# Moving the normalisation of x from ScalarE to VectorE, in a reordered attention round

### What does this kernel compute?

```python
x = x + _L0_xattn_ref(_layernorm(x, axis=-1), ctx_768, Wq, Wk, Wv, Wout, bout)
x = x + _L0_ffn_ref(_layernorm(x, axis=-1), Wr, rb, W1, W2, W3, Ws1, Ws2, Ws3)
...
q = (x @ Wq).reshape(b, n, HEADS, DIM_HEAD)
k = (context @ Wk).reshape(b, m, HEADS, DIM_HEAD)
v = (context @ Wv).reshape(b, m, HEADS, DIM_HEAD)
sim = jnp.einsum('bihd,bjhd->bhij', q, k) * SCALE
attn = jax.nn.softmax(sim, axis=-1)
out = jnp.einsum('bhij,bjhd->bihd', attn, v).reshape(b, n, HEADS * DIM_HEAD)
return out @ Wout + bout
```

### What does the change do?

The rows of x are normalised on VectorE with one tensor_scalar per batch (subtract the mean, multiply by the reciprocal deviation), in place of ScalarE's activate with a bias. GpSimd no longer makes the negated mean and the bias. The order of the calls is new in all five programs, as are the banks of the units. In the diff below the last pair's unit order and banks, the removed tiles and semaphores, and the later parts of the ScalarE and VectorE bodies are left out.

```diff
@@ -35,17 +35,17 @@
 
 
 PROLOGUE = ["k00", "k10", "k20", "k30", "xt", "v00", "v10", "q0"]
-OPENED = ["k21", "v20", "k01", "k11", "q1", "v11", "v01", "v21", "k31", "w1", "k00", "xt", "k30", "q0", "k10",
-          "k20", "v10", "v00", "w0"]
-UNITS = ["k21", "v20", "k01", "k11", "q1", "v11", "v01", "w1", "v21", "k31", "xt", "k00", "k30", "q0", "k10",
-         "k20", "v10", "v00", "w0"]
+OPENED = ["v20", "k21", "q1", "k11", "k01", "v11", "v21", "k31", "v01", "w1", "k00", "xt", "k30", "q0", "k10",
+          "k20", "v00", "v10", "w0"]
...
@@ -430,24 +429,23 @@
             def body(p, two_more=True):
                 first = isinstance(p, int) and p == 0
                 if not first:
+                    store(2 * p - 1, 1, done_count(p, False, "w1"))
+                    sp.dma_start(x_res[1][:], batch_of(2 * p + 1)).then_inc(res_loaded[1], 16)
                     sp.wait_ge(half_lo, 3 * p)
                     store_half(p - 1)
+                store(2 * p, 0, done_count(p, False, "w0"))
                 if two_more:
+                    sp.wait_ge(ctx_lo_ready[1], p + 2)
+                    load_ctx(2 * p + 5, 1)
+                sp.dma_start(x_res[0][:], batch_of(2 * p + 2)).then_inc(res_loaded[0], 16)
+                if two_more:
+                    sp.wait_ge(xn_ready, p + 2)
+                    sp.dma_start(x_in[:], x_rows(2 * p + 4, 2)).then_inc(x_loaded, 16)
                     sp.wait_ge(ctx_lo_ready[0], p + 2)
                     load_ctx(2 * p + 4, 0)
                 if not first:
-                    store(2 * p - 1, 1, done_count(p, False, "w1"))
                     sp.wait_ge(stage_free, 16 * p)
                     load_half(p)
-                if two_more:
-                    sp.wait_ge(ctx_lo_ready[1], p + 2)
-                    load_ctx(2 * p + 5, 1)
-                    sp.wait_ge(xn_ready, p + 2)
-                    sp.dma_start(x_in[:], x_rows(2 * p + 4, 2)).then_inc(x_loaded, 16)
-                store(2 * p, 0, done_count(p, False, "w0"))
-                if not first:
-                    sp.dma_start(x_res[1][:], batch_of(2 * p + 1)).then_inc(res_loaded[1], 16)
-                sp.dma_start(x_res[0][:], batch_of(2 * p + 2)).then_inc(res_loaded[0], 16)
 
             sp.wait_ge(aw_hi, len(AW))
...
@@ -497,13 +494,9 @@
             def rstd_of(n):
 
                 pool.wait_ge(var_ready, n)
-                pool.tensor_tensor(minus_mean[:], mean_var[:, :, 0], minus_one[:], ALU.mult)
                 pool.tensor_tensor(var_eps[:], mean_var[:, :, 1], eps[:], ALU.add).then_inc(var_eps_ready, 1)
                 pool.wait_ge(var_eps_ready, n)
-                wait(pool, xn_ready, n - 1)
-                pool.tensor_tensor(rstd[:], var_eps[:], minus_half[:], ALU.pow).then_inc(rstd_only, 1)
-                pool.wait_ge(rstd_only, n)
-                pool.tensor_tensor(x_bias[:], minus_mean[:], rstd[:], ALU.mult).then_inc(rstd_ready, 1)
+                pool.tensor_tensor(rstd[:], var_eps[:], minus_half[:], ALU.pow).then_inc(rstd_ready, 1)
 
             def split_values(name, b, n_hi, n_v, at_v):
 
...
@@ -584,28 +577,28 @@
 
             def body(p):
                 first = isinstance(p, int) and p == 0
-                lo_of_weights(p, 0)
+                run(p, False, "v20")
                 normalise(p, 0)
                 if not first:
                     add_bout(0, p + 1)
-                run(p, False, "v20")
-                rstd_of(p + 2)
                 normalise(p, 1)
                 run(p, False, "v11")
                 normalise(p, 2)
+                rstd_of(p + 2)
                 normalise(p, 3)
+                lo_of_weights(p, 0)
+                normalise(p, 4)
                 lo_of_weights(p, 1)
+                run(p, False, "v21")
+                normalise(p, 5)
+                run(p, False, "v01")
+                normalise(p, 6)
                 lo_of_weights(p, 2)
-                normalise(p, 4)
-                run(p, False, "v01")
-                normalise(p, 5)
-                run(p, False, "v21")
-                normalise(p, 6)
-                run(p, False, "v10")
                 run(p, False, "v00")
-                normalise(p, 7)
                 if not first:
                     add_bout(1, p + 1)
+                normalise(p, 7)
+                run(p, False, "v10")
 
             rounds(pool, body)
...
-            def normed(n):
-
-                act.wait_ge(rstd_ready, n)
-                act.wait_ge(x_loaded, 16 * n)
-                for j in range(2):
-                    last = act.activation(xn[:, j, :], x_in[:, j, :], ACT.Identity, bias=x_bias[:, j:j + 1],
-                                          scale=rstd[:, j:j + 1])
-                last.then_inc(xn_ready, 1)
-
             def ctx_hi(i, n, p=None):
 
                 act.wait_ge(ctx_loaded[i], 16 * n)
                 if p is not None:
-                    act.wait_ge(unit_made, unit_count(p, False, ("v20", "k31")[i]))
+                    act.wait_ge(unit_made, unit_count(p, False, ("v20", "v01")[i]))
                 act.activation(cT_hi[i][:], ctx_in[i][:], ACT.Copy).then_inc(ctx_hi_ready[i], 1)
 
             ctx_hi(0, 1)
             for n, name in enumerate(PROLOGUE):
-                if name == "xt":
-                    normed(1)
...
@@ -752,56 +734,55 @@
                 first = isinstance(p, int) and p == 0
                 if not first:
                     high_of_probs(p - 1, 6)
+                run(p, False, "v20")
                 run(p, False, "k21")
-                hi_of_weights(p, 0)
-                run(p, False, "v20")
+                run(p, False, "q1")
                 exponential(p, 0, 0)
                 if not first:
                     copy_cross(p - 1, 6)
+                    high_of_probs(p - 1, 7)
                 exponential(p, 0, 1)
                 if not first:
-                    high_of_probs(p - 1, 7)
                     high_of_sums(p - 1, 6)
-                run(p, False, "k01")
-                hi_of_weights(p, 1)
                 run(p, False, "k11")
-                run(p, False, "q1")
-                exponential(p, 1, 0)
+                ctx_hi(0, p + 2, p)
                 if not first:
                     copy_cross(p - 1, 7)
+                run(p, False, "k01")
+                exponential(p, 1, 0)
                 exponential(p, 1, 1)
+                run(p, False, "v11")
                 high_of_probs(p, 0)
+                exponential(p, 2, 0)
+                exponential(p, 2, 1)
                 if not first:
                     high_of_sums(p - 1, 7)
-                ctx_hi(0, p + 2, p)
-                run(p, False, "v11")
-                run(p, False, "v01")
-                exponential(p, 2, 0)
-                exponential(p, 2, 1)
-                hi_of_weights(p, 2)
+                hi_of_weights(p, 0)
+                run(p, False, "v21")
...
@@ -895,7 +876,6 @@
         @block.vector
         def _(dve):
             def statistics(n):
-                wait(dve, rstd_ready, n - 1)
                 dve.wait_ge(x_loaded, 16 * n)
                 dve.bn_stats(stats[:, 0, :], x_in[:, 0, :])
                 dve.bn_stats(stats[:, 1, :], x_in[:, 1, :]).then_inc(stats_done, 1)
@@ -903,6 +883,14 @@
                 dve.wait_ge(stats_done, n)
                 dve.bn_aggr(mean_var[:, 0, :], stats[:, 0, :])
                 dve.bn_aggr(mean_var[:, 1, :], stats[:, 1, :]).then_inc(var_ready, 1)
+
+            def normed(n):
+                dve.wait_ge(rstd_ready, n)
+                dve.wait_ge(var_ready, n)
+                for j in range(2):
+                    last = dve.tensor_scalar(xn[:, j, :], x_in[:, j, :], mean_var[:, j, 0:1], rstd[:, j:j + 1],
+                                             ALU.subtract, ALU.mult)
+                last.then_inc(xn_ready, 1)
 
             def first_statistics():
...
@@ -953,6 +941,7 @@
                     ctx_lo(0, 1)
                     for i in (0, 1, 3):
                         split_lo(dve, i)
+                    normed(1)
                     for i in (4, 5):
                         split_lo(dve, i)
...
@@ -1062,50 +1051,51 @@
                     low_of_probs(p - 1, 6)
                 maximum(p, 0)
                 run(p, False, "k21")
-                statistics(p + 2)
+                run(p, False, "q1")
                 if not first:
                     add_cross(p - 1, 6)
                     add_most(p - 1, 6)
-                reciprocal(p, 0)
-                if not first:
                     low_of_probs(p - 1, 7)
                     low_of_sums(p - 1, 6)
+                reciprocal(p, 0)
+                run(p, False, "k11")
                 maximum(p, 1)
-                run(p, False, "k01")
-                run(p, False, "k11")
-                run(p, False, "q1")
+                ctx_lo(0, p + 2)
                 if not first:
                     add_cross(p - 1, 7)
+                reciprocal(p, 1)
+                run(p, False, "k01")
```

(137 more changed lines are left out.)

### Where does the old version spend its time?

How to read it: one execution, slowest core, us unless ns; L and a number is a source line. 1 busy time by engine, 2 the same in 40 slices (tenths; PEclk the granted TensorE clock), 3 DMA queues, 4 the chain that set the end, 5 groups by cost and what they waited for, 6 DMA issues and landing times. The chain is left out here.

```text
span 1099.8 us, 25512 instructions
## 1 busy us (share of the span) xinstructions
PE 1059.2 (96%) x7342; PEld 929.1 (84%) x7342; DVE 742.3 (67%) x1937; ACT 697.8 (63%) x1653; POOL 711.9 (65%) x661
## 2 busy tenths in 40 slices
PE   5899999999999999999998889999999999999996
PEld 4688888888888888888886789999988888888886
DVE  3588888888888888888888657677533433433332
ACT  4788888888888888888886744442343343443442
POOL 2988898889888988898888636666033323332233
PEclk8999999999999999999999889999999999999999
DMA  7114314431443144314520376223483354333861
GB/s 216 47 32 140 104 47 127 139 104 45 129 139 104 42 131 139 103 41 134 165 102 13 110 263 239 100 86 131 142 227 60 56 127 99 55 56 59 270 175 15
DMA packets 83985, 124.06 MB, mean 113 GB/s; under 512 B 7904, under 2 KB 48080, under 8 KB 83920
## 3 DMA queue, kind: packets, MB, share of 16 engines
q1 hardware_dynamic: 63664, 99.86, 27.8%
q0 software_dynamic: 11760, 15.15, 7.6%
q10 hardware_dynamic: 8496, 8.22, 2.6%
HBM read 74.44 MB, written 49.68 MB: 113 GB/s over the span
## 5 line engine op out<-in xcount | busy, mean ns | idle before, releaser
L560 POOL TENSOR_TENSOR probs<-probs,first_rows 112x750 f32<-112x750 f32 x128 | 184.0, 1438 | 69.8 <-DVE first_rows L1013 68.8
L1798 POOL DMA_INDIRECT out<-stage,to_row x48 | 74.9, 1560 | 175.0 <-ACT stage L1850 111.4
L2078 DVE TENSOR_TENSOR hT_lo<-banks,hT_hi 128x512 fp32r<-128x512 f32 x63 | 43.6, 691 | 184.5 <-ACT hT_hi L1842 184.5
L748 ACT ACTIVATE probs<-banks,first_rows 112x375 f32<-112x375 f32 x256 | 145.2, 571 | 18.7 <-DVE first_rows L1000 16.6
L1000 DVE TENSOR_REDUCE first_rows<-banks 112x2 f32<-112x750 f32 x128 | 119.6, 934 | 31.6 <-PE banks L1385 29.7
L517 POOL TENSOR_TENSOR v_both<-v_raw,v_both 125x512 fp32r<-125x512 f32 x96 | 123.6, 1287 | 7.5
L1006 DVE TENSOR_TENSOR pT<-banks,pT 125x672 fp32r<-125x672 f32 x128 | 108.8, 850 | 20.0 <-ACT pT L739 18.9
L513 POOL TENSOR_TENSOR v_both<-v_raw,one 125x512 fp32r<-125x512 f32 x96 | 111.3, 1159 | 13.3 <-ACT v_raw L661 13.3
L1399 PEld LDWEIGHTS banks<-pT,v_both 125*128 125x128 f32 x768 | 100.1, 193 | 16.7 <-issue 10.6
L1399 PE MATMUL banks<-pT,v_both 125*128 125x224 f32 x768 | 111.5, 281 | 1.6 <-DVE oT_lo L1031 1.6
L1411 PE MATMUL banks<-ident,probs 112*125 112x112 f32 x768 | 107.1, 276 | 2.8 <-POOL probs L560 2.8
(11 more groups left out here) (287 smaller groups left out, 3075.6 us busy)
## 6 DMA issues: line engine op xcount, KB each, us to landing
w_split_scratch<-stage SPq DMA_DIRECT2D x16, 1536.0 KB, 6.6
ring<-w_split_scratch SPq DMA_DIRECT2D x16, 1536.0 KB, 12.1
stage<-in_L_ffn_W SPq DMA_DIRECT2D x48, 256.0 KB, 2.9
ctx_in<-in_ctx SPq DMA_DIRECT2D x32, 376.0 KB, 4.2
xg<-x_sorted_scratch ACTq DMA_DIRECT2D x59, 136.0 KB, 2.2
x_in<-in_x SPq DMA_DIRECT2D x16, 224.0 KB, 3.4
x_res<-in_x SPq DMA_DIRECT2D x32, 112.0 KB, 2.1
x_scratch<-x SPq DMA_DIRECT2D x32, 112.0 KB, 1.9
```

The costliest lines, as they stand in the source:

```text
L560: pool.tensor_tensor(probs[:, two, :], probs[:, two, :], inv_sum[:, 2 * s:2 * s + 2].rearrange("p (e o) -> p e o", o=1).to_broadcast([N, 2 ...
L748: act.activation(probs[:, h % 4, :], S_BANKS[0:N, e, 0:M], ACT.Exp, bias=neg_max[:, h:h + 1], accum_out=row_sum[:, h:h + 1]).then_inc(exp_ ...
```

### How fast was the old version?

| | before |
|---|---|
| median of 3 runs, us | 1098.73 |
| lowest, us | 1098.54 |
| profiled execution: own time / span, us | 1102.16 / 1099.8 |
| mean granted TensorE clock, share of full | 0.983 |
| TensorE busy | 1059.2 us (96%) |
| TensorE weight loads busy | 929.1 us (84%) |
| activates that write xn from 100 to 500 us, two in each of 11 rounds: starts of the first and the last | 122.5 and 490.2 us |
| load of one context, 376 KB, median from issue to landing | 4.2 us |
| VectorE / ScalarE / GpSimd busy | 742.3 / 697.8 / 711.9 us |

### What was predicted before the run?

TensorE was taken to bound the rounds of attention, with the moved work worth near zero directly and small waits winning 2 to 3 us: 1098.7 less 2.7, or 1096 us, range 1087 to 1109.

### What happened to the run time?

New time over old: 1.0197, so slower.

The changed kernel takes 1122.13 us (median of 8 runs), the kernel before 1100.71 us in the same comparison: a ratio of 1.0197, interval [1.0176, 1.0218]. It is slower, clear of noise; whether by more than 2% the interval leaves open. One run of the kernel before took 1287.53 us, and the ratios here compare the fast runs alone. The forecast was 1096 us with a range of 1087 to 1109.

A forecast was written before the change was run, and what follows sets the result against it.

The forecast's parts named there:

- TensorE is the bound, the matmuls are the same: Rounds of attention: TensorE is busy all 100 us from 300 to 400 us, and the change takes no matmul away.
- VectorE gains at most 0.8 us a round: VectorE, each round: two added tensor_scalars on 112x256, at most 405 ns each like its addition of that shape.
- None of it lies on the matmuls' path: ScalarE, GpSimd, VectorE: some 4 us or more idle a round, moved work off the matmuls' path, direct worth near zero.
- The even batch's next context, now loaded at the end of a round, arrives just in time: Transfer queue: load behind a store and three loads lands 4.2 us after issue, read some 8 us of matmuls later.
- the strongest way to a slower end: Even batch's context load lands 2 us late in each of 14 rounds, TensorE starves, about 1127 us; slower by over 2%: 0.09.
- The new order wins 2 to 3 us of small waits: Weight loads' named waits, 0.35 us a round, 5 us over 15 rounds: half expected back, nothing from issue gaps.
- ScalarE's relief is worth near nothing by itself: ScalarE, each round: loses two activates of 590 ns, 1.2 us, off the matmuls' path, so direct worth near zero.

### Why was the forecast wrong?

The main cause, outright: in its place in VectorE's queue the normalisation was held by GpSimd. The reciprocal just ahead of it releases a GpSimd multiply of 1.44 us, and VectorE's second tensor_scalar did not finish until that multiply did, 0.15 us after it in each round but the first, where it outlasted one more GpSimd instruction. The pair took 1.86 us in place of 0.74, stood ahead of the low half of the head sums, and TensorE idled up to 0.9 us for it, 11.0 us in the ten rounds from 100 to 500 us. Swapping the reciprocal and the normalisation, with the load below already moved, took the kernel from 1114.24 to 1100.65 us, 13.6 of the 21.4 us lost. The other 7.9 us came from one load, the even batch's next context.

- **TensorE is the bound, the matmuls are the same: right.** Its busy sum is 1059.4 us against 1059.2. That is why 0.9 us of idle time in each round shows almost whole in the end: without it a round took 36.9 us in place of 37.9.
- **VectorE gains at most 0.8 us a round: wrong, the step that failed first.** The price was read from the addition of the same shape, 405 ns. Alone the tensor_scalar does cost 412 ns. With GpSimd's multiply under way the second of each pair took 1.53 us, in the first round 2.75, and the 30 of them 29.1 us, where ScalarE had needed 16.2. The addition was a poor model: one of its operands is in PSUM, and it stayed at 416 ns. The trace of the kernel before had a better hint. VectorE's low half of the context, which reads two tiles in SBUF, took 0.93 us at 245.59 with GpSimd idle, and 1.33 us at 227.05, beside a GpSimd multiply that ran from 226.14 to 227.58. From 100 to 500 us of the kernel before (min, median, max in ns):

```profile
L946 DVE TENSOR_TENSOR cT_lo<-ctx_in,cT_hi x21: 931/1300/1329, 116.9 to 484.1; 128x752 fp32r<-128x752 f32 x21
```

- **None of it lies on the matmuls' path: wrong.** VectorE had some 4 us of idle time a round, but its instructions run in the order of their queue, and the next instruction behind the pair was one that TensorE's next sums wait for. Idle time elsewhere in the round does not help it.
- **The even batch's next context, now loaded at the end of a round, arrives just in time: wrong by 1.3 us a round.** The forecast had named this load, placed behind a store and three loads, as the strongest way to a slower end, with 2 us of lateness in each of 14 rounds and 1127 us. ScalarE waited 14.4 us for it in 11 rounds. The load was issued 4.4 us after the store of w0's rows and landed 5.1 us after that, where the forecast had set 8 us of matmuls against 4.2 us from issue to landing: the issues ahead of it, 1.00 to 1.18 us each for three loads, were the term that had no price. Loading it in mid-round gave 7.9 us back, 0.6 us a round by the trace (37.9 us against 38.5); the rest did not reach TensorE. The price of 4.2 us was itself a median of two kinds: in the kernel before, the load issued at 273.98 just behind a store of 1536 KB landed after 6.8 us, and the other, issued at 283.41, after 3.9. Such a store was also ahead of the load here, and what it added was not measured. The 1127 us lie near the measured 1122.13 by luck, as this load made only 7.9 of the 21.4 us.
- **The new order wins 2 to 3 us of small waits: not seen.** With both causes removed the kernel stands at 0.9992 of the one before, interval [0.9973, 1.0011]; its rounds are still some 0.2 us longer, with a new wait for a copy on ScalarE, and an earlier start of the rounds makes up for them.
- **ScalarE's relief is worth near nothing by itself: not shown apart.** It was busy 78.5 us of 100 where it had been 84.0, and the kernel was slower, but no run has the relief alone. In the new order with the early load the two activates back on ScalarE, in one place, took the kernel from 1100.65 to 1116.45 us.

That the cost hangs on GpSimd's neighbours, and not on the 0.8 us of work, shows in three more runs. The changed kernel with the pair behind the low half instead, where both of the two are held, took 2.25 us for them and 1137.26 us in all. The old order with the pair on VectorE took 3.07 us for them and 1147.39 us in all, some 20 us of it with rounds at a lower granted clock. With the pair where GpSimd waits for VectorE it took 0.74 us, and the kernel as long as the one before. What stays open is whether the new order could gain with the normalisation elsewhere on ScalarE; in the one place tried, ahead of two copies out of PSUM, it took 1116.45 us.

### What carries over to other kernels?

Before work such as this tensor_scalar goes to VectorE from SBUF to SBUF, look at what GpSimd runs in that very microsecond, and above all at what the VectorE instruction just ahead releases there: try such work ahead of that release. A VectorE instruction from SBUF to SBUF whose time has two values in the old trace, the longer one beside GpSimd, is the sign to look for. In a kernel that is 100% busy on TensorE, ask of each moved instruction which instruction stands behind it in its queue, and who waits for that one. When a reordering moves a load, add up every transfer issued ahead of it since the last quiet time, with the time that each issue takes.

### What did the runs show of the hardware?

A fp32 tensor_scalar on 112x256 from SBUF to SBUF took 405 to 415 ns with GpSimd idle and 1.53 us when a GpSimd tensor_tensor got under way ahead of it; the pairs shown in the changed kernel and in the one with the late normalisation ended 0.14 and 0.15 us after GpSimd's instruction did. In the latter two in a row were each held, once for a multiply and once for the split behind it. One alone can be held for two: in the old order with the pair on VectorE the second took 2.75 us, through the multiply and a split. This agrees with the Trainium skill, SBUF — State Buffer, section "SBUF: two separate sides", by which VectorE in a two-port mode and GpSimd contend for one pair of ports and the later one "fully blocks"; which mode the tensor_scalar ran in, the trace does not show. GpSimd loses too, but by less than the overlap: its multiply took 1.44 us where no tensor_scalar was ahead of it, 1.55 us where the first one had 0.25 us left to run, and 1.71 us where both began within 0.01 us and the tensor_scalar took 0.40. An activate of this shape on ScalarE took 587 to 617 ns from 100 to 500 us, in the kernel before and in the new order.
